# Masked attention over a graph on one core: TensorE's transposes placed between its products

**Profile.** One profiled execution on the slowest core, in us unless ns is written; L12 is line 12 of the kernel. 1 busy time (PEld: TensorE's weight loads), 2 busy tenths in 40 slices (PEclk: granted clock), 3 DMA queues, 4 the chain that ended last, 5 costly groups with the idle time before them and its releaser, 6 DMA issues.

```text
span 1107.2 us, 22037 instructions
## 1 busy us (share of the span) xinstructions
PE 1055.2 (95%) x6078; PEld 645.7 (58%) x6078; DVE 981.9 (89%) x2725; ACT 865.9 (78%) x1301; POOL 114.8 (10%) x234
## 2 busy tenths in 40 slices
PE   2999999999999999999999999999999999999996
PEld 2556665665565565565565665666566556556563
DVE  4999988999899899889899899898899989989995
ACT  3988878788778777877887787788778877877783
POOL 2000002002102102102001100200200210210200
PEclk9999999999999999999999999999999999999998
DMA  9543444435343434443543434443434534343400
GB/s 277 190 171 119 167 149 158 150 135 184 121 171 133 171 126 159 143 161 122 182 160 124 165 139 171 133 171 131 173 137 148 169 135 170 134 168 121 153 35 10
DMA packets 52967, 164.31 MB, mean 148 GB/s; under 512 B 3616, under 2 KB 28320, under 8 KB 52896
## 3 DMA queue, kind: packets, MB, share of 16 engines
q1 hardware_dynamic: 52896, 163.66, 42.8%
HBM read 160.50 MB, written 3.15 MB: 148 GB/s over the span
## 4 chain that ended last, share of the span: by engine, by line
PE 78%; DVE 8%; issue 7%; ACT 4%; SPq 1%; DVEq 1%; DMA 1%; POOLq 0%; ACTq 0%; POOL 0%
PE T L404 19%; PE O L416 10%; PE O L418 10%; PE O L417 10%; PE S L395 9%; PE S L397 9%; PE S L396 9%; DVE pT_low L668 2%; PE O L424 2%; ACT scores L516 2%; DVE scores L648 1%; ACT pT_high L522 1%; DVE mask L638 1%; SPq L244 1%; DMA scores<-in_x_dram 1%
## 5 line engine op out<-in xcount | busy, mean ns | idle before, releaser
L522 ACT ACTIVATE pT_high<-T 128x512 f16<-128x512 f32 x576 | 339.9, 590 | 195.1 <-PE T L404 195.1
L668 DVE SCALAR_TENSOR_TENSOR pT_low<-T,pT_high 128x512 f16<-128x512 f32 x576 | 395.4, 687 | 55.6 <-ACT pT_high L522 52.0
L648 DVE CUSTOM_DVE_ANT_0 scores<-S,mask 128x512 f32<-128x512 f32 x576 | 393.6, 684 | 32.8 <-issue 20.8
L404 PEld LDWEIGHTS T<-ident,scores 128*128 128x128 f32 x2304 | 287.9, 141 | 111.4 <-ACT scores L516 0.7
L404 PE MATMUL T<-ident,scores 128*128 128x128 f32 x2304 | 345.5, 273 | 0.2 <-ACT scores L516 0.2
L516 ACT ACTIVATE scores<-scores,nbias,e_scale 128x1536 f32<-128x1536 f32 x192 | 318.4, 1658 | 0.7 <-DVE nbias L663 0.7
L416 PE MATMUL O<-pT_high,v_high 128*128 128x512 f16 x576 | 218.8, 380 | 17.5 <-DVE pT_low L668 17.2
L395 PE MATMUL S<-kT_high,qg_high 128*128 128x512 f16 x576 | 218.4, 379 | 1.7 <-DVE qg_low L593 1.7
L417 PE MATMUL O<-pT_low,v_high 128*128 128x512 f16 x576 | 218.4, 379 | 0.0
L397 PE MATMUL S<-kT_high,qg_low 128*128 128x512 f16 x576 | 218.4, 379 | 0.0
L418 PE MATMUL O<-pT_high,v_low 128*128 128x512 f16 x576 | 218.3, 379 | 0.0
(11 more groups left out here) (73 smaller groups left out, 589.3 us busy)
## 6 DMA issues: line engine op xcount, KB each, us to landing
adj_sb<-in_adj_dram SPq DMA_DIRECT2D x192, 768.0 KB, 5.6
scores<-in_x_dram SPq DMA_DIRECT2D x4, 768.0 KB, 9.2
x_res<-in_x_dram SPq DMA_DIRECT2D x12, 256.0 KB, 2.9
out_dram<-o_sb SPq DMA_DIRECT2D x12, 256.0 KB, 2.4
v_raw<-in_L_gnn_input_dram SPq DMA_DIRECT2D x3, 768.0 KB, 7.4
v_raw<-in_L_gnn_input_dram SPq DMA_DIRECT2D x1, 512.0 KB, 8.2
v_raw<-in_L_gnn_input_dram SPq DMA_DIRECT2D x1, 256.0 KB, 6.4
w_sb<-in_L_gnn_weight_dram SPq DMA_DIRECT2D x1, 64.0 KB, 1.8
```

The lines of the kernel that those rows point to most:

```text
L404: last = nc.tensor.transpose(T[k % 3][:, i * P:(i + 1) * P], scores[:, q % 2, i, k * P:(k + 1) * P], ident[:])
L522: nc.scalar.activation(pT[0][:, k % 3], T[k % 3][:], ACT.Copy, scale=PROB_SHIFT).then_inc(high_ready, 1)
L648: nc.vector.tensor_tensor_reduce(out=scores[:, vq % 2, i, cols], in0=S[k % 3][:], in1=mask[:, i, cols], scale=1.0, scalar=-3e38, op0=ALU.s ...
L668: nc.vector.scalar_tensor_tensor(out=pT[1][:, k % 3], in0=T[k % 3][:], scalar=PROB_SHIFT, in1=pT[0][:, k % 3], op0=ALU.mult, op1=ALU.subtr ...
```

**Timings so far.**

| | before |
|---|---|
| median of three runs | 1110.98 us |
| the profiled execution | 1109.04 us |
| its span | 1107.2 us |
| TensorE busy | 1055.2 us (95%) |
| VectorE busy | 981.9 us (89%) |
| ScalarE busy | 865.9 us (78%) |
| GpSimd busy | 114.8 us (10%) |
| granted TensorE clock | 0.996 of full speed |

**Reference program.**

```python
def _L0_gnn_ref(xx_anchor, input, adj, weight):
    NEG_PAD = jnp.float32(-2 ** 32 + 1)
    anchor_adj = jnp.einsum('md,de,ne->mn', xx_anchor, weight, input)
    scores = jnp.where(adj > 0, anchor_adj, NEG_PAD)
    atten = jax.nn.softmax(scores / 0.07, axis=1)
    return atten @ input

x = _layernorm(x + _L0_gnn_ref(x, L0_gnn_input, adj, L0_gnn_weight), axis=-1)
```

**Modification.** The three score products, the four transposes and the three products with v of a step stood in this order: S S S T T T T P P P. Now it is S T S T S T P T P P, in every step but the first of a unit (k = 0), where the transposes stay in a row behind the products. The waits stay with the first instruction of each kind, the signals with the last.

```diff
@@ -381,42 +381,48 @@
             spread_powers(2)
             product_of_x(0)
 
-            def scores_of(V, vq, k):
+            def score(V, vq, k, part):
+
                 i, c = divmod(k, CHUNKS)
-                wait(pe, s_used, BLOCKS * V + k - 2)
-                if vq == 0 and c == 0:
-                    if isinstance(V, int) and V == 0:
-                        pe.wait_ge(qlow_set, 1)
-                    else:
-                        pe.wait_ge(qg_ready, V - TILES + i + 1)
+                if part == 0:
+                    wait(pe, s_used, BLOCKS * V + k - 2)
+                    if vq == 0 and c == 0:
+                        if isinstance(V, int) and V == 0:
+                            pe.wait_ge(qlow_set, 1)
+                        else:
+                            pe.wait_ge(qg_ready, V - TILES + i + 1)
                 cols = slice(vq * QCOLS + c * CH, vq * QCOLS + (c + 1) * CH)
                 rows = slice(i * P, (i + 1) * P)
-                bank = S[k % 3]
-                nc.tensor.matmul(bank[:], qg[0][:, rows], kT[0][:, cols], start=True, stop=False)
-                nc.tensor.matmul(bank[:], qg[0][:, rows], kT[1][:, cols], start=False, stop=False)
-                nc.tensor.matmul(bank[:], qg[1][:, rows], kT[0][:, cols], start=False, stop=True).then_inc(s_ready, 1)
-
-            def turn_block(U, q, k):
-                if k == 0:
-                    pe.wait_ge(exp_done, TILES * (U + 1))
-                wait(pe, low_ready, BLOCKS * U + k - 2)
-                for i in range(TILES):
-                    last = nc.tensor.transpose(T[k % 3][:, i * P:(i + 1) * P], scores[:, q % 2, i, k * P:(k + 1) * P], ident[:])
-                last.then_inc(t_ready, 1)
-
-            def product(U, q, j):
-                pe.wait_ge(low_ready, BLOCKS * U + j + 1)
-                if j == 0:
-                    wait(pe, merged, 1 + TILES * (U - 1))
-                    if isinstance(U, int) and U == 0:
-                        pe.wait_ge(qlow_set, XB)
-                        pe.wait_ge(v_low, CHUNKS)
+                h, l = ((0, 0), (0, 1), (1, 0))[part]
+                last = nc.tensor.matmul(S[k % 3][:], qg[h][:, rows], kT[l][:, cols], start=(part == 0), stop=(part == 2))
+                if part == 2:
+                    last.then_inc(s_ready, 1)
+
+            def turn_tile(U, q, k, i):
+
+                if i == 0:
+                    if k == 0:
+                        pe.wait_ge(exp_done, TILES * (U + 1))
+                    wait(pe, low_ready, BLOCKS * U + k - 2)
+                last = nc.tensor.transpose(T[k % 3][:, i * P:(i + 1) * P], scores[:, q % 2, i, k * P:(k + 1) * P], ident[:])
+                if i == TILES - 1:
+                    last.then_inc(t_ready, 1)
+
+            def product(U, q, j, part):
+
+                if part == 0:
+                    pe.wait_ge(low_ready, BLOCKS * U + j + 1)
+                    if j == 0:
+                        wait(pe, merged, 1 + TILES * (U - 1))
+                        if isinstance(U, int) and U == 0:
+                            pe.wait_ge(qlow_set, XB)
+                            pe.wait_ge(v_low, CHUNKS)
                 n = q * BLOCKS + j
-                a = dict(start=(j == 0), stop=False)
-                nc.tensor.matmul(O[q % 2][:], v[0][:, n, :], pT[0][:, j % 3], **a)
-                nc.tensor.matmul(O[q % 2][:], v[0][:, n, :], pT[1][:, j % 3], start=False, stop=False)
-                nc.tensor.matmul(O[q % 2][:], v[1][:, n, :], pT[0][:, j % 3], start=False,
-                                 stop=(j == BLOCKS - 1)).then_inc(pv_done, 1)
+                l, h = ((0, 0), (0, 1), (1, 0))[part]
+                last = nc.tensor.matmul(O[q % 2][:], v[l][:, n, :], pT[h][:, j % 3], start=(j == 0 and part == 0),
+                                        stop=(j == BLOCKS - 1 and part == 2))
+                if part == 2:
+                    last.then_inc(pv_done, 1)
 
             def turn_back(U, q):
                 pe.wait_ge(oT_ready, U + 1)
@@ -427,27 +433,29 @@
             def period(U, q, g):
                 for k in range(BLOCKS):
                     V, vq, vk = score_step(U, q, k)
-                    if exists(V):
-                        scores_of(V, vq, vk)
+                    if k >= LAG:
+                        W, wq, wk = U, q, k - LAG
+                    else:
+                        W, wq, wk = U - 1, (q - 1) % QUARTERS, BLOCKS + k - LAG
+                    for part in range(3):
+                        if exists(V):
+                            score(V, vq, vk, part)
+                        if exists(U) and k > 0:
+                            turn_tile(U, q, k, part)
                     if isinstance(U, int) and U == -1:
 
                         for kind, b in turns_in_step[k]:
                             turn(kind, b)
                         if k >= 1:
                             product_of_x(k)
-                    if k == 0:
-                        if exists(U - 1):
-                            product(U - 1, (q - 1) % QUARTERS, BLOCKS - LAG)
-                        if exists(U):
-                            turn_block(U, q, k)
-                        continue
-                    if exists(U):
-                        turn_block(U, q, k)
-                    if k >= LAG:
-                        if exists(U):
-                            product(U, q, k - LAG)
-                    elif exists(U - 1):
-                        product(U - 1, (q - 1) % QUARTERS, BLOCKS + k - LAG)
+                    for part in range(3):
+                        if exists(W):
+                            product(W, wq, wk, part)
+                        if exists(U) and k > 0 and part == 0:
+                            turn_tile(U, q, k, TILES - 1)
+                    if exists(U) and k == 0:
+                        for i in range(TILES):
+                            turn_tile(U, q, k, i)
                     if k == 3 and exists(U - 1):
                         turn_back(U - 1, (q - 1) % QUARTERS)
                 if isinstance(U, int) and U == 1:
```

**Predicted.** The prediction took TensorE, busy for 95% of the span, to set the time: unchanged 1.73 us steps, plus 12 to 24 times 0.33 us of lost slack (4 to 8 us), taken as 3.5 us, gave 1114.5 us, range 1109.5 to 1120.5 us.

**Outcome.** Slower: a run takes 0.72% more time than it did.

| | before | after |
|---|---|---|
| median | 1111.04 us (1110.56 to 1111.19, 4 runs) | 1118.49 us (1117.47 to 1120.21, 4 runs) |
| ratio | | 1.0072 (95%: 1.006 to 1.0084) |
| the profiled execution, its span | 1109.04 us, 1107.2 us | 1119.48 us, 1117.7 us |

What follows compares the result with a forecast made beforehand.

Steps and rivals of the forecast that it cites:

- TensorE's step stays 1.73 us: TensorE's loop step: reordering six products and four transposes adds and removes nothing, so the same 1.73 us, 576 times.
- The transpose itself seems to last 0.109 us, whatever is loaded beside it: TensorE's transposes: an f16-weight product loaded in 0.10 us still starts 0.11 us after the last, so order saves nothing.
- the rival that a transpose is paced by its own weight load: TensorE's transposes: loads hide behind products, 0.22 us less a step, VectorE then limits, about 1040 us; faster given 0.14.
- VectorE's load at 22.5 us in 25: Rival's limit: VectorE, loaded 22.5 us in 25, would not let through the full gain of 0.22 us a step.
- What moves is slack: From transposes through ScalarE and VectorE to the product with v two steps on: 0.33 us of slack goes.
- One to two stretches in each of 12 groups: Stretches of TensorE waits for pT_low: 12 to 24 in all, each paying 0.33 us.
- a VectorE that is busy 24 of 25 us: Where a group ends: VectorE is nearly full and TensorE already waits for pT_low, 44 times, 17.2 us.
- Most steps have 1 us or more left: Slack before the products with v: most steps have at least 1 us, against 0.33 us lost.
- The lost slack is paid about once per stretch, not per wait: In a stretch of TensorE's waits VectorE runs without a gap, so 0.33 us is paid about once.
- The scores that come out 0.22 us later: Each step's last score product ends two transposes later, +0.22 us; listed among what moves.
- the 4 to 8 us: Whole-kernel loss before any discount: 12 to 24 stretches of waits times 0.33 us.
- some waits will be absorbed by VectorE's later idle time: Discount on the summed loss of 4 to 8 us, from which the prediction took 3.5 us.

**Why the prediction was right, and where its sum fell short.**

The prediction was 1114.5 us, with 1109.5 to 1120.5 us as the range; the kernel took 1118.49 us.

The main cause of the 7.5 us: in each step the fourth transpose moved behind the first product with v. (A step is one round of TensorE's score products, transposes and products with v; twelve steps are a unit and four units a group.) The bank of transposes is complete 0.21 us later, ScalarE and VectorE get it later, and in two places of a group TensorE waits for pT_low, the low halves of the probabilities that they make from it: at the group's end, and where VectorE stands still for about 2.6 us at the turn of its loop. There this delay is added to the wait; in the second place the moved transpose also stands behind the product that waits. With that one transpose alone moved, the kernel took 1118.15 us; with the other three spread between the score products and the fourth left in front of the products with v, it took 1111.09 us, against 1111.21 us before and 1118.49 us with the whole change.

- TensorE's step stays 1.73 us: right. The trace after shows 1.73 us from step to step. Starts 0.22 us apart behind a product and 0.11 us behind a transpose hold in either order, so the ten instructions cost the same in both as long as none waits.
- "The transpose itself seems to last 0.109 us, whatever is loaded beside it", against the rival that a transpose is paced by its own weight load and would cost half behind a product: the prediction held, no gain came. In the new order each f32 weight load lies beside a product of 0.22 us, and the next instruction still starts 0.11 us after the transpose. The records give 141 ns on average for such a load, and 98 ns for an f16 one. The Trainium skill, "TensorE: Matmul & The Clock Gate", section "LDWEIGHTS (loading the stationary operand)", gives P / 1.2 ns for P columns; 107 ns for 128 columns is the estimate by it, close to the 109 ns between transposes, and would have spoken for the rival. Hiding that load bought nothing here. (The prediction put VectorE's load at 22.5 us in 25; the row that it names has 22.29. Nothing hangs on it.) Which unit inside TensorE holds a transpose to 0.109 us no run here separates.
- What moves is slack, 0.22 us for the transposes' end and 0.11 us for the first product with v: right. The time from the end of pT_low to its first product fell by 0.33 us, for one in the eighth of a unit's twelve blocks, from 1.05 to 0.72 us. But not each stretch of waits pays 0.33 us, as the prediction had it: at the group's end all three waits end only 0.21 us later, as the last of them stands in a unit's first step, where no transpose has moved behind the waiting product. The unit with VectorE's loop restart is 0.35 us longer on average, for 0.22 + 0.11. The 0.11 us is read from the traces; no run moves the first product with v alone.
- "One to two stretches in each of 12 groups": the number, 21 full places in the loop, came out right by luck. The reason given, a VectorE that is busy 24 of 25 us, fits the group's end only. The second place is where VectorE does nothing for 2.6 us, and the prediction does not name it.
- "Most steps have 1 us or more left": not so, and harmless here by a narrow margin. In the trace before, about half of the steps (299 of 576) have less than 1 us between the end of pT_low and its first product. A product that waits shows 0.06 us there. For the ninth of a unit's twelve blocks it was 0.51 us in the second quarter of a group and 0.45 us in the third; after the change it is 0.18 and 0.12 us. In the run that puts all four transposes behind the first product with v, which takes 0.65 us away, both of these waited.
- "The lost slack is paid about once per stretch, not per wait": right. Three waits in a row at the group's end cost 0.21 us together.
- The scores that come out 0.22 us later: named in the prediction among what moves, without a price, and worth nothing. With the scores 0.22 us later and the transposes' end restored the time was that of before; with the scores 0.44 us later and the transposes 0.22 us earlier the kernel was faster, 1106.96 us.
- The step of the sum that fell short: of the 4 to 8 us that the prediction worked out it took 3.5 us, because "some waits will be absorbed by VectorE's later idle time". Nothing was absorbed. VectorE catches up, but TensorE sets the time, and what it has waited is gone: the two units of a group in which it never waits take 21.22 us in both kernels, so there is no later gap in its work to give it back. The sum without that discount is 11 times 0.21 us and 10 times 0.35 us, 5.8 us, and 0.9 us in the first and last units, against 6.7 us measured in the loop. The remaining 0.8 us of the 7.5 us, between the medians, is not settled; the two traces alone differ by 3.7 us ahead of the loop, through TensorE's clock for the most part, which says nothing of the order.

With the transposes moved 0.22 us the other way, ahead of the last score product, and the products with v left in place, the loop became 4.4 us shorter. So the relation runs both ways.

**What to carry to other kernels.**

In this kernel the order of a full engine's instructions within a step cost nothing by itself (1.73 us in either order); it set when results are handed over and when results are asked for. Put first what starts the longest chain through other engines (here the transposes), last what needs that chain's end, and what nobody waits for in between. To price a reordering, find the places where the full engine already waits, take the shift of the hand-over plus the work that now stands behind the waiting instruction, once per place, and discount nothing unless that engine has idle time of its own later; then look for steps whose slack is smaller than the shift, which open new waits (here the first product with v moved 0.44 us forward and the transposes 0.22 us back, and the waits that this opened cost 10 us).

**What the runs showed of the hardware.**

- VectorE stands still for 2.46 to 2.76 us at each of the ten turns of its loop in the kernel before, and 2.64 to 2.70 us after, most of it put down to "issue". TensorE starts its product 0.9 to 1.2 us late there before the change, 1.4 to 1.5 us after it, so this is the largest single wait in a group. The Trainium skill, "Runtime: NRT & Kernel Launch", section "Instruction fetch mechanics", says that a taken branch whose target is not among the two pages of instructions at hand forces a fetch of the target page before execution goes on. The trace before agrees so far as it goes: the stops come once per turn of the loop, and a packet of 8 KB of the queue for instructions starts 0.41 to 0.70 us into each of the ten. That packet takes 0.3 to 0.55 us and the stop lasts 1.6 to 1.8 us beyond it, so the rest is open; that the fetch is the cause no run here shows.
- The start of the kernel is not the same in each run. In the profiled run after the change the f16 products of 512 columns came 0.43 us apart from 34.7 to 38.5 us, the pace of 1.2 GHz, and then 0.22 us apart, that of 2.4 GHz; in the one before they came 0.22 us apart from 33.6 us on. In both TensorE had just been idle for 1.7 us, and the instructions up to there were the same. After the change the clock was low before that idle time already: two f32 products of 512 columns at 31 us took 2.05 us, and 1.10 us before the change. The profile's granted clock gives 1.00 for both stretches, so in these two traces only the distance of the starts tells it. In the other four traces most of these nine products came 0.43 us apart too, and there the granted clock shows it, 0.50 to 0.69 of full speed from 34.7 to 38.5 us. The first turning back came at 88.1 us before, and at 90.0, 90.1, 91.2, 91.7 and 91.8 us in the other five traces, in no relation to their order within a step. A difference of 2 to 3 us between two single spans can come from this alone, so the loop's length is the better measure.
